# A vision-transformer block with top-k attention and routed experts: three adds moved to GpSimd, a spread and a layer norm moved to other slots

### What does this kernel compute?

```python
out = jnp.concatenate([cls, tokens], axis=1) + pos           # position add
h = jnp.concatenate([cls_tok, out], axis=1)
topv, top_idx = jax.lax.top_k(q @ k.T / 4, 26)                # per head, rows of 198
attn_w = zeros.at[top_idx].set(softmax(topv))
h = h + ((attn_w @ v) @ Wo.T + bo)                            # attention add
x = layernorm(h)
gating, index = jax.lax.top_k(softmax(x @ gate_weight).T, 24) # per expert
h = h + scatter_add(gating * expert(x[index]))                # combine add
```

### What does the change do?

Three adds that TensorE made as matmuls with the identity (position into `Hs`, residual into `H1`, `H1` into the output `Y`) become GpSimd adds in slots 8, 17 and 14, with semaphores of their own. The embedding's 20 matmuls are spread anew over eight slots. The normaliser spread goes from slot 8 to slot 10 and uses transposes for its two wide products; the output projection goes from slots 14 and 15 to 15 and 16, the second layer norm two slots later, and the copy of `xn2T` from slot 23 to 24.

```diff
-    EMBED = (4, 4, 3, 3, 3, 3, 2, 2)
+    EMBED = (3, 3, 3, 3, 2, 2, 2, 2)
...
# sync
-                    sp.wait_ge(h_copied, s.group(1) + 1)
-                    sp.wait_ge(proj_done, past(s.group(1) - 1))
+                    sp.wait_ge(h_added, s.group(1) + 1)
+                    sp.wait_ge(h1_added, past(s.group(1) - 1))
...
-                    sp.wait_ge(y_copied, g + 1)
+                    sp.wait_ge(y_added, g + 1)
...
# gpsimd
-                    if t == 18 and s.runs(2):
+                    if t == 8 and s.runs(0):
...
+                        pool.wait_ge(h_copied, g + 1)
+                        pool.tensor_tensor(Hs[:, :, :].rearrange("p (i c) d -> p i c d", i=G),
+                                           Hs[:, :, :].rearrange("p (i c) d -> p i c d", i=G),
+                                           posb[:, :, :].rearrange("p (a c) d -> p a c d", a=1)
+                                           .broadcast_to([LC, G, 2, D]), ALU.add).then_inc(h_added, 1)
+                    if t == 14 and s.runs(4):
...
+                        pool.wait_ge(y_copied, g + 1)
+                        pool.wait_ge(h1_added, g + 1)
+                        pool.tensor_tensor(Y[:, :, :], Y[:, :, :], H1[p][:, :, :], ALU.add).then_inc(y_added, 1)
+                    if t == 17 and s.runs(2):
...
+                        pool.wait_ge(h1_copied, g + 1)
+                        pool.wait_ge(hr_copied, 16 * (g + 1))
+                        pool.tensor_tensor(H1[p][:, :, :], H1[p][:, :, :], HR[p][:, :, :], ALU.add).then_inc(h1_added, 1)
+                    if t == 20 and s.runs(2):
                         refine(mv2, rstd2, var2_exp, newton2, s.group(2))
...
# vector
-                if t == 17 and s.runs(2):
+                if t == 19 and s.runs(2):
                     layer_moments(stats2, mv2, stat2_step, s.group(2))
...
-                        layer_stats(Hs, h_copied, stats, mv, stat_step, newton, s.group(0))
-                    if t == 16 and s.runs(2):
-                        layer_stats(H1[s.parity(2)], h1_copied, stats2, mv2, stat2_step, newton2, s.group(2))
+                        layer_stats(Hs, h_added, stats, mv, stat_step, newton, s.group(0))
+                    if t == 18 and s.runs(2):
+                        layer_stats(H1[s.parity(2)], h1_added, stats2, mv2, stat2_step, newton2, s.group(2))
...
# scalar
-                    if t == 9 and s.runs(2):
+                    if t == 10 and s.runs(2):
...
                         act.wait_ge(ri_done, g + 1)
...
-                    if t == 14 and s.runs(2):
+                    if t == 16 and s.runs(2):
                         p, g = s.parity(2), s.group(2)
                         act.wait_ge(proj_done, g + 1)
-                        act.wait_ge(y_done, past(g - 1))
+                        act.wait_ge(y_added, past(g - 1))
...
-                    if t == 17 and s.runs(2):
+                    if t == 19 and s.runs(2):
                         inv_std(mv2, rstd2, stat2_step, var2_exp, newton2, s.group(2))
...
-                    if t == 20 and s.runs(2):
+                    if t == 22 and s.runs(2):
                         p, g = s.parity(2), s.group(2)
                         act.wait_ge(newton2, 7 * g + 7)
...
-                    if t == 23 and s.runs(2):
+                    if t == 24 and s.runs(2):
                         g = s.group(2)
                         act.wait_ge(xn2T_done, g + 1)
...
# tensor
                         for n in range(sum(EMBED[:t]), sum(EMBED[:t + 1])):
-                            r, part = divmod(n, QS + 1)
+                            r, part = divmod(n, QS)
...
-                            else:
-                                ins = pe.matmul(dst, ident[0:LC, 0:LC], posb[:, c, :], start=False, stop=True)
...
-                    if t == 8 and s.runs(2):
+                    if t == 10 and s.runs(2):
...
-                            pe.matmul(pA[:, i * L:i * L + 128],
-                                      rwide[:, lo:lo + H, :].rearrange("p h e -> p (h e)"),
-                                      ident[:, :], start=True, stop=True)
+                            pe.transpose(pA[:, i * L:i * L + 128],
+                                         rwide[:, lo:lo + H, :].rearrange("p h e -> p (h e)"), ident[:, :])
...
-                    if t in (14, 15) and s.runs(2):
...
+                    if t in (15, 16) and s.runs(2):
...
-                            pe.wait_ge(hr_copied, 16 * (g + 1))
...
-                            ins = pe.matmul(dst, ident[0:LC, 0:LC], HR[p][:, r, :], start=False, stop=r == R - 1)
...
-                        pe.matmul(dst, ident[0:LC, 0:LC], H1[s.parity(4)][:, r, :], start=True, stop=False)
                         for n in range(NSC):
...
```

More of the change, by code:

```diff
@@ L209, in vit_block @@
         h_copied = sem("h_copied")
+        h_added = sem("h_added")
         stat_step = sem("stat_step")
@@ L245, in vit_block @@
         h1_copied = sem("h1_copied")
+        h1_added = sem("h1_added")
         stat2_step = sem("stat2_step")
@@ L282, in vit_block @@
         y_copied = sem("y_copied")
+        y_added = sem("y_added")
         N_W_LOADS = 18
@@ L542, in body @@
                         pool.tensor_tensor(OT[:, :, :], OS[:, :, :], RI[:, :, :], ALU.mult).then_inc(o_made, 1)
-                    if t == 18 and s.runs(2):
+                    if t == 8 and s.runs(0):
+                        g = s.group(0)
+                        if s.known() and g == 0:
+                            pool.wait_ge(posb_ready, 1)
+                        pool.wait_ge(h_copied, g + 1)
[4 more added lines that the diff above has]
+                    if t == 14 and s.runs(4):
+                        p, g = s.parity(4), s.group(4)
+                        pool.wait_ge(y_copied, g + 1)
+                        pool.wait_ge(h1_added, g + 1)
+                        pool.tensor_tensor(Y[:, :, :], Y[:, :, :], H1[p][:, :, :], ALU.add).then_inc(y_added, 1)
+                    if t == 17 and s.runs(2):
+                        p, g = s.parity(2), s.group(2)
+                        pool.wait_ge(h1_copied, g + 1)
+                        pool.wait_ge(hr_copied, 16 * (g + 1))
+                        pool.tensor_tensor(H1[p][:, :, :], H1[p][:, :, :], HR[p][:, :, :], ALU.add).then_inc(h1_added, 1)
+                    if t == 20 and s.runs(2):
                         refine(mv2, rstd2, var2_exp, newton2, s.group(2))
@@ L995, in _ @@
             pe.wait_ge(w_loaded, 16 * N_W_LOADS)
-            pe.wait_ge(posb_ready, 1)
             pe.wait_ge(bias_split, 7)
@@ L1059, in body @@
                         for n in range(sum(EMBED[:t]), sum(EMBED[:t + 1])):
-                            r, part = divmod(n, QS + 1)
+                            r, part = divmod(n, QS)
                             i, c = divmod(r, 2)
                             dst = pA[0:LC, r * D:r * D + D]
[L1063 to L1067, removed]
-                            else:
-                                ins = pe.matmul(dst, ident[0:LC, 0:LC], posb[:, c, :], start=False, stop=True)
+                            kp = min(SH, P - SH * part) * CP
+                            lo = XPAD + P * (LC * c - 2) + SH * part
+                            src = X[0:kp, i, lo:lo + P * (LC - 1) + 1:P]
+                            ins = pe.matmul(dst, src, tokWT[0:kp, part, :], start=part == 0, stop=part == QS - 1)
                         if t == len(EMBED) - 1:
@@ L1127, in body @@
                             ins.then_inc(pv_done, 1)
-                    if t in (14, 15) and s.runs(2):
-                        p, g = s.parity(2), s.group(2)
-                        if t == 14:
+                    if t in (15, 16) and s.runs(2):
+                        g = s.group(2)
+                        if t == 15:
                             pe.wait_ge(o_made, g + 1)
-                            pe.wait_ge(hr_copied, 16 * (g + 1))
                             pe.matmul(pO[0:LC, 0:R * D], ones3[:, :], bias3[:, 2:3, :].broadcast_to([96, R, D]),
                                       start=True, stop=False)
-                        for r in range(2 * (t - 14), 2 * (t - 14) + 2):
+                        for r in range(2 * (t - 15), 2 * (t - 15) + 2):
                             dst = pO[0:LC, r * D:r * D + D]
-                            pe.matmul(dst, OT[:, r // 2, LC * (r % 2):LC * (r % 2 + 1)], WT[:, 3, :],
-                                      start=False, stop=False)
-                            ins = pe.matmul(dst, ident[0:LC, 0:LC], HR[p][:, r, :], start=False, stop=r == R - 1)
-                        if t == 15:
+                            ins = pe.matmul(dst, OT[:, r // 2, LC * (r % 2):LC * (r % 2 + 1)], WT[:, 3, :],
+                                            start=False, stop=r == R - 1)
+                        if t == 16:
                             ins.then_inc(proj_done, 1)
@@ L1240, in body @@
                         dst = pD[0][0:LC, r * D:r * D + D]
```

(3 more changed lines are left out.)

### What does the profiler show before the change?

One profiled execution on the slowest core, in us unless ns is written; L12 is line 12 of the kernel. 1 busy time (PEld: TensorE's weight loads), 2 busy tenths in 40 slices (PEclk: granted clock), 3 DMA queues, 4 the chain that ended last, 5 costly groups with the idle time before them and its releaser, 6 DMA issues. The chain is left out here.

```text
span 2427.3 us, 64502 instructions
## 1 busy us (share of the span) xinstructions
PE 2061.4 (85%) x13675; PEld 1602.1 (66%) x13675; DVE 2124.1 (88%) x10733; ACT 1608.7 (66%) x5484; POOL 965.2 (40%) x1731
## 2 busy tenths in 40 slices
PE   3577889889888888888888888888888888888898
PEld 2455776667767666766766676676667766766677
DVE  1799999998989999898989989899998989999920
ACT  1355777776767767676767767677776767776642
POOL 2122444443434444343444434344443434444431
PEclk8577898888979888897979989898998989988755
DMA  7643233433422334331344333223443422340000
GB/s 120 72 54 44 35 46 51 57 57 48 57 33 43 52 57 57 48 57 29 46 53 57 53 52 50 40 43 52 57 57 48 57 42 42 46 54 12 5 4 7
DMA packets 153188, 114.97 MB, mean 47 GB/s; under 512 B 13690, under 2 KB 148456, under 8 KB 152776
## 3 DMA queue, kind: packets, MB, share of 16 engines
q1 hardware_dynamic: 152776, 110.50, 33.7%
HBM read 90.98 MB, written 6.49 MB: 40 GB/s over the span
## 5 line engine op out<-in xcount | busy, mean ns | idle before, releaser
L644 DVE MATCH_REPLACE8 left<-top,left 128x198 f32<-128x198 f32 x2400 | 819.4, 345 | 5.6 <-issue 5.6
L581 POOL TENSOR_TENSOR prob<-left,ex 128x198 f32<-128x198 f32 x800 | 485.3, 609 | 843.6 <-DVE left L644 460.1
L631 DVE MAX8 top<-left 128x8 f32<-128x198 f32 x2400 | 771.1, 347 | 0.9 <-issue 0.5
L790 ACT ACTIVATE ex<-pS,nmax 128x198 f32<-128x198 f32 x800 | 341.6, 427 | 210.1 <-DVE left L644 162.6
L631 DVE MAX8 top<-pS 128x8 f32<-128x198 f32 x800 | 286.2, 358 | 159.3 <-issue 149.4
L1014 PE MATMUL pS<-KT,QM 128*128 128x198 f32 x1024 | 294.4, 372 | 119.7 <-ACT ex L790 119.4
L798 ACT ACTIVATE extop<-top,nmax 128x26 f32<-128x26 f32 x800 | 251.4, 314 | 190.3 <-DVE top L631 185.8
L1255 PE MATMUL pT<-ident,prob 128*99 128x128 f32 x1600 | 371.2, 318 | 0.6 <-ACT PT L812 0.6
L1255 PEld LDWEIGHTS pT<-ident,prob 128*99 128x99 f32 x1600 | 253.5, 191 | 99.2 <-issue 81.2
L572 POOL TENSOR_SCALAR hotS<-tok_iota,slotv 96x198 f32<-96x198 f32 x256 | 264.7, 1035 | 88.5 <-ACT slotv L862 84.5
L1067 PE MATMUL pA<-tokWT,X 126*99 126x128 f32 (+1 forms) x1280 | 288.0, 358 | 7.0 <-ACT xn2T L961 3.7
(11 more groups left out here) (160 smaller groups left out, 3333.0 us busy)
## 6 DMA issues: line engine op xcount, KB each, us to landing
X<-in_x_dram SPq DMA_DIRECT2D x192, 150.1 KB
X<-in_x_dram SPq DMA_DIRECT2D x192, 149.3 KB
X<-in_x_dram SPq DMA_DIRECT2D x192, 148.5 KB
QM<-QT SPq DMA_DIRECT2D x256, 24.8 KB, 1.9
HR<-Hs SPq DMA_DIRECT2D x32, 198.0 KB
out_dram<-Y SPq DMA_DIRECT2D x32, 198.0 KB
PT<-in_L_tok_W_dram SPq DMA_DIRECT2D x1, 294.0 KB, 2.7
PT<-in_L_ffn_b_dram SPq DMA_DIRECT2D x6, 8.0 KB
```

What stands on the lines that cost most here:

```text
L581: pool.tensor_tensor(prob[:, q.buf, :], left[:, q.buf, :], ex[:, q.buf, :], ALU.mult) \
L631: dve.max(top[:, q.buf, 8 * r:8 * r + 8], src).then_inc(top_found[r], 1)
L644: dve.match_replace(left[:, q.buf, :], what, src, TAKEN).then_inc(taken[r], 1)
L790: act.activation(ex[:, q.buf, :], pS[q.par][:, 0:L], ACT.Exp, bias=nmax[:, q.buf:q.buf + 1]) \
```

### What were the times without the change?

| | us |
|---|---|
| median of 3 runs (2413.65 to 2433.69) | 2428.51 |
| profiled execution, its own time | 2429.03 |
| its span in the trace | 2427.3 |

### What was predicted before the run?

VectorE was taken to set the pace, its idle 4.4 us a step being all the change could win. Terms -2.0 + 0.3 - 0.5 + 0.9 = -1.3 us over 32 steps, -42 us, and +4: about 2,390 us, range 2,325 to 2,435.

### What happened to the run time?

The edit cost 2.7% of the run time.

The changed kernel takes 2,487.2 us (median of 4, 2,483.5 to 2,493.1) against 2,421.6 us for the kernel before in the same comparison: 1.0273 times as long, 95% interval 1.0242 to 1.0304. It was forecast faster; it is slower by 65.6 us.

What follows compares the result with a forecast made beforehand.

Steps and rivals of the forecast that it cites:

- gain of 1.7 us a step from the stall at slot 8: Slot 8, TensorE waiting for ScalarE's copy of Hs: 2.0 us a step back, less 0.3 us for slot 10's attention matmuls.
- 0.5 us from lighter embedding slots: Embedding slots without identity matmuls on TensorE: only these help VectorE, about 0.5 us a step.
- the term "+0.9 us": Step's end, copy of xn2T at slot 24: next embedding's wait may delay second scores about 1 us; summed as +0.9 us.
- The worst case of the prediction: xn2T wait takes its whole slot, 2.4 us, adds hold up products; step grows 0.9 us: 2,460 us (slower by over 1%: 0.13).
- The other half of that case: GpSimd: the moved adds hold up its products, part of the case where a step grows by 0.9 us.
- estimate 1.25 us: GpSimd: one add of 512 takes about 1.25 us, by the slope of its products' times; three add 3.7 us.

### Why was the prediction wrong?

The prediction had a gain of 1.7 us a step from the stall at slot 8, 0.5 us from lighter embedding slots, and a loss of 0.9 us from the later copy of `xn2T`, and came to 2,390 us. Measured were 2,487.2 us. (A step passes two images through 25 slots, one for each tile of attention scores; `xn2` is the output of the second layer norm, and `xn2T` its transpose.)

**Main cause.** The second layer norm two slots later makes TensorE wait at slot 24 for `xn2`, which ScalarE makes in slot 22 (49.9 us in 23 steps, 2.2 us each, none before), and at slot 0 for the copy of `xn2T` (8.2 us in all; 2.7 us before). TensorE's granted clock falls to 0.60, 0.50 and 0.53 of full speed in slots 24, 0 and 1, that is mostly to 1.2 GHz, where embedding, experts and logits come together. These three slots grow from 9.48 to 14.06 us a step. The late norm alone, put into the kernel before, made it 142.6 us slower (2,561.6 against 2,419.0 us); the changed kernel with the norm, and the projection and adds that feed it, back in the old slots took 2,376.6 us, 110.6 us less than the change.

**The step that failed** is the term "+0.9 us" for the end of the step. It priced one wait, that of the embedding for the copy of `xn2T`, at less than a slot; the end of the step grew by 4.58 us. Two things were missing. First, the prediction did not follow the norm's move to its other reader: TensorE reads `xn2` in slot 24. Its scores of slot 24 wait only for ScalarE's exponentials of slot 22, and `xn2` now comes after these in the same slot. In one step TensorE began those scores at 1,289.07 us, ScalarE made `xn2` from 1,290.25 to 1,291.89 us, and TensorE, after 2.32 us of waiting, went on at 1,291.94 us. The trace of the kernel before had the warning: in one of its steps `xn2` was ready at 1,330.70 us and read at 1,333.64 us, 2.9 us of slack, and two slots are 4.8 us. With the copy of `xn2T` alone put back, the kernel took 2,442.0 us, so that copy is 45 us of the loss and the rest of the late norm, with the projection that feeds it, 65 us. Second, it priced a wait at its own length. The same wait also costs clock: with seven identity matmuls added in front of the two waits the kernel took 2,408.2 us, 79 us less than without. TensorE still waited after them (1.01 and 0.97 us in one step), and `xn2` came no sooner. The Trainium skill's page "TensorE: Matmul & The Clock Gate", in "Part 1: The HAM clock gate", says that the throttled state is the default and activity lifts it; the traces agree, 0.50 in slot 0 of the changed kernel and 0.83 with the added work.

**Where the loss falls.** The kernel before already ran slot 0 at a mean clock of 0.55 at every second end of a step, those at which its loop body of two steps starts over (11.92 us for slots 24, 0 and 1); at the ends between, the clock was 1.00 (7.43 us). The later norm brings the clock of slot 0 down at both: 14.58 and 13.61 us.

**The other way was named, with the wrong size.** The worst case of the prediction let the stall move to the `xn2T` wait, at 2,460 us. It did move, mostly to the wait for `xn2`, and onto slots where TensorE has no time to spare: in one step of the kernel before it is busy 2.41 of 2.41 us in slot 0 and 2.53 of 2.53 us in slot 1, at full clock. At half clock the end of the step lost 4.58 us, twice the 2.31 us won at slots 8 and 9. The other half of that case, adds that hold up GpSimd's products, did not come: a product took 608 ns (609 before), and TensorE's weight loads waited 3.5 us for products in all (1.2 before).

**What was right.** The stall at slot 8 went: slots 8 and 9 fell from 9.77 to 7.46 us, 2.31 us against the 1.7 us that were forecast. The granted clock of slot 9 went from 0.53 to 1.00 with it; how much of the gain is clock was not tried. The adds took 1.27 us each (estimate 1.25 us), and VectorE was not slowed: its MAX8 and MATCH_REPLACE8 took 346 and 343 ns on average where they ran during an add, 347 and 345 ns elsewhere. The Trainium skill's page "SBUF — State Buffer", in "SBUF: two separate sides", says that GpSimd and VectorE share one pair of ports under an exclusive lock, which VectorE takes part in only in a two-port mode or with two SBUF inputs. No block is seen in these two instructions; whether they ask for that pair, no run here shows. Taking the identity matmuls off TensorE did it no harm: with the norm in its old slots the kernel is 1.7% faster than before. That this is about what had been forecast for the whole is chance: without the loss of 0.9 us the forecast's terms come to 2.2 us a step, and this kernel gained 1.6 us (70.52 to 68.96 us). The 0.5 us from lighter embedding slots did not show: in it slots 2 to 7 take what they took before, to 0.01 us.

**The gain of the spread is not additive.** The move of the spread alone gave 19 us (2,399.6 against 2,419.0 us) where 2.31 us a step would give 70 us: with it the clock fell in slots 20 to 22 (0.65 to 0.73; before 0.89 to 0.96) and the step's end grew by 1.16 us. What lowers the clock there was not settled.

### What carries over to other kernels?

When work moves to a later slot, list every reader of its result and how far ahead of the producer's engine that reader runs; here the reader on TensorE was the one that counted. The slack is in the trace of before: from the end of the producer to the start of the reader. Price a wait of TensorE not by its length alone but by the work that follows it, at half clock: 2.2 us of waiting a step cost 4.6 us here, because slots without slack came next. Where such a wait can't be moved, filling it with matmuls that nobody reads is a test that takes one edit, and here it won back 79 us.

### What did the runs show of the hardware?

- Work that computes nothing used made the kernel 3.2% faster (2,487.2 to 2,408.2 us). Ten added matmul passes took 1.38 us at 2.4 GHz, and the eight passes of a quarter of the experts take 0.99 us at that clock and 1.78 us at 1.2 GHz, beside weight loads.
- Twelve matmuls fewer a step did not bring TensorE's busy time down: 2,074.0 us against 2,061.4 us, while the mean granted clock fell from 0.849 to 0.792.
- In the kernel before, slot 24 takes 5.1 to 5.8 us in every second step of the loop and 2.4 us in the others. The program's loop body holds two steps, and these are the ends at which it starts over; TensorE's idle time there is put down to "issue" or to a wait for ScalarE's exponentials (1.8 to 2.3 us), and its granted clock in slot 0 is 0.55 then, 1.00 at the other ends. That the loop itself is the cause was not tried.
